# Moving the first score maxima, the order of key and query loads, and the order of products in a projection

### Which function is being tuned?

```
x = batch + attention(layernorm(batch))
qkv = xn @ (sigma_param / sigma * W_qkv)        # sigma = c W d, spectral norm
att = softmax(causal(q @ k.T * 16 ** -0.5))
attention = (att @ v) @ (sigma_param / sigma * W_proj)
```

### What does the change do?

`EARLY` is the table of maxima. It had 0 and 2 behind the halves of step 2 (chunk 1), 4 and 4 in step 3 (chunk 2), 5 and 5 in step 4 (chunk 3); it now has none in step 2 and 5 in each half of steps 3 and 4. SyncE issued the query loads at the end of step 0, after a wait for the query store; it now does both in step 1, behind the loads of chunk 0's keys and ahead of the store of chunk 0's keys. The projection of queries and keys now runs its four products with the high part of x first, and waits for the low part only ahead of the last two.

```diff
@@ -81,7 +81,7 @@
 FILL = (NFIRST - 3, *range(NFIRST - 1, NFIRST + 1 + AHEAD))
 PROLOGUE = NFIRST + 1 + AHEAD
 
-EARLY = {2: (0, 2), 3: (4, 4), 4: (5, 5)}
+EARLY = {3: (5, 5), 4: (5, 5)}
 MAX0 = sum(map(sum, EARLY.values()))
 assert MAX0 == FIRST
 
@@ -537,12 +537,12 @@
                 sp.wait_ge(s_klo, n * KC + 1)
                 if c != "q":
                     first_group(n * KC, c)
+                if n == QSEQ + 1:
+                    stored(QSEQ * KC)
+                    load_queries(0)
                 store_split(n * KC)
                 sp.wait_ge(s_klo, n * KC + 2)
                 store_split(n * KC + 1)
-                if c == "q":
-                    stored(n * KC)
-                    load_queries(0)
 
             for i in range(KC, 2 * KC):
                 stored(i)
@@ -1017,15 +1017,20 @@
             def project(n, m):
 
                 w0 = 0 if n == QSEQ else D
+                xt_hi, xt_lo = xt[n % XTR]
+                pe.wait_ge(s_xhi, n + 1)
                 pe.wait_ge(s_wlo, min(n, 1) + 1)
-                pe.wait_ge(s_xlo, n + 1)
                 if n > 0:
 
                     pe.wait_ge(s_klo, (n - 1) * KC + m + 1)
                 ms = slice(w0 + m * P, w0 + (m + 1) * P)
                 for k in range(KC):
-                    mm = three(pk[m], wq_hi[:, k, ms], wq_lo[:, k, ms], xt[n % XTR][0][:, k, :], xt[n % XTR][1][:, k, :],
-                               k == 0, k == KC - 1)
+                    pe.matmul(pk[m], wq_hi[:, k, ms], xt_hi[:, k, :], start=(k == 0), stop=False)
+                    pe.matmul(pk[m], wq_lo[:, k, ms], xt_hi[:, k, :], start=False, stop=False)
+
+                pe.wait_ge(s_xlo, n + 1)
+                for k in range(KC):
+                    mm = pe.matmul(pk[m], wq_hi[:, k, ms], xt_lo[:, k, :], start=False, stop=(k == KC - 1))
                 mm.then_inc(s_k, 1)
 
             def project_values(i, half):
```

### Where does the old version spend its time?

The page is one execution under the profiler, slowest core; times in us unless marked ns, Lnnn a source line. Parts: engine busy times, 40 slices in busy tenths (PEclk is TensorE's granted clock), DMA queues, the critical chain, the costliest instruction groups (busy, mean ns, idle before and its releaser), DMA issues.

```text
span 397.4 us, 7461 instructions; the slowest of 8 cores (392.3 to 397.4 us)
## 1 busy us (share of the span) xinstructions
PE 369.9 (93%) x2757; PEld 295.1 (74%) x2759; DVE 268.4 (68%) x648; ACT 224.7 (57%) x401; POOL 152.6 (38%) x226
## 2 busy tenths in 40 slices
PE   0676999999999999999999999999999999999996
PEld 0565766455565464554478999999999999999996
DVE  2583665898888989927346887586956779475443
ACT  3683454367777777768857754636345463553331
POOL 9462071144514543551156492131332304322231
PEclk9998899999999999999999999999999999999999
DMA  7885749369612002030054000000000000000000
GB/s 186 194 185 181 235 127 192 66 186 235 136 40 82 2 2 80 3 141 20 2 132 202 2 2 2 0 2 0 2 2 0 2 2 0 2 2 26 2 2 26
DMA packets 14218, 26.89 MB, mean 68 GB/s; under 512 B 3307, under 2 KB 7766, under 8 KB 13782
## 3 DMA queue, kind: packets, MB, share of 16 engines
q1 hardware_dynamic: 13558, 26.24, 24.7%
q10 hardware_dynamic: 624, 0.18, 0.4%
HBM read 19.01 MB, written 5.78 MB: 62 GB/s over the span
## 4 chain that ended last, share of the span: by engine, by line
PE 69%; DVE 13%; ACT 6%; DMA 5%; issue 4%; SPq 2%; POOL 0%; ACTq 0%; DVEq 0%
PE bank L1106 8%; PE ps L994 8%; PE ps L995 8%; PE ps L996 8%; PE bank L1149 6%; PE bank L994 5%; PE ps L1126 5%; PE bank L996 5%; PE bank L995 5%; DVE part L1421 4%; PE ps L1129 3%; DMA xs<-xk_in 2%; PE bank L1152 2%; DMA q_split<-kst 2%; DVE hf L1664 1%
## 5 line engine op out<-in xcount | busy, mean ns | idle before, releaser
L994 PE MATMUL ps<-xtf,whi 128*128 128x256 f32 x320 | 91.3, 285 | 1.4 <-DVE hf L1664 1.4
L996 PE MATMUL ps<-xtf,w_lo 128*128 128x256 f32 x320 | 90.6, 283 | 0.0
L995 PE MATMUL ps<-xtf,whi 128*128 128x256 f32 x320 | 90.6, 283 | 0.0
L754 POOL TENSOR_TENSOR hh<-hf,hh 128x512 fp32r<-128x512 f32 x30 | 39.4, 1312 | 105.8 <-ACT hh L970 105.8
L1106 PE MATMUL bank<-kp,qp 97*128 97x512 f32 x144 | 59.3, 438 | 5.6 <-DMA kp<-kst 3.4
L970 ACT ACTIVATE hh<-hf 128x512 fp32r<-128x512 f32 x40 | 25.3, 632 | 66.7 <-DVE hf L1664 66.6
L994 PEld LDWEIGHTS ps<-xtf,whi 128*128 128x128 f32 x320 | 61.2, 191 | 2.1 <-POOL w_lo L640 1.0
L995 PEld LDWEIGHTS ps<-xtf,whi 128*128 128x128 f32 x320 | 61.3, 191 | 0.0
L996 PEld LDWEIGHTS ps<-xtf,w_lo 128*128 128x128 f32 x320 | 61.2, 191 | 0.0
L1664 DVE SCALAR_TENSOR_TENSOR hf<-ps,b,sil 128x256 f32<-128x256 f32 x80 | 35.0, 478 | 33.6 <-PE ps L996 20.6
L1421 DVE TENSOR_REDUCE part<-bank 128x1 f32<-128x512 f32 x84 | 53.2, 685 | 6.4 <-PE bank L1106 6.2
(11 more groups left out here) (222 smaller groups left out, 698.0 us busy)
## 6 DMA issues: line engine op xcount, KB each, us to landing
w_raw<-wffn_in SPq DMA_DIRECT2D x10, 768.0 KB, 6.8
k_split<-kst SPq DMA_DIRECT2D x8, 512.0 KB, 3.1
kp<-k_split SPq DMA_DIRECT2D x6, 512.0 KB, 14.7
xs<-xk_in SPq DMA_DIRECT2D x4, 512.0 KB, 10.2
qp<-q_split SPq DMA_DIRECT2D x24, 64.0 KB, 3.7
kp<-kst SPq DMA_DIRECT2D x24, 64.0 KB, 2.0
kp<-k_split SPq DMA_DIRECT2D x3, 384.0 KB, 7.2
q_split<-kst SPq DMA_DIRECT2D x2, 512.0 KB, 7.0
```

Of the source, the lines that this page charges most:

```text
L754: pool.tensor_tensor(hh[u % HRING][1][:, :, :], hf[u % 2][:, :, :], hh[u % HRING][0][:, :, :].bitcast(f32), ALU.subtract).then_inc(s_hlo, 1)
L994: pe.matmul(out_ap, lh, rh, start=start, stop=False)
L995: pe.matmul(out_ap, lh, rl, start=False, stop=False)
L996: return pe.matmul(out_ap, ll, rh, start=False, stop=stop)
```

### How long did it take before?

| what | value |
|---|---|
| time, median of 3 runs | 397.51 us (397.46 to 399.56) |
| the profiled execution's own time | 399.15 us |
| span of its slowest core (core 2) | 397.4 us |
| spans of the 8 cores | 392.3 to 397.4 us |
| TensorE matmuls, busy | 369.9 us (93%) |
| VectorE busy | 268.4 us (68%) |
| ScalarE busy | 224.7 us (57%) |
| GpSimd busy | 152.6 us (38%) |
| TensorE busy in 30 to 40 us | 6.62 us of 10 |
| TensorE busy in 40 to 50 us | 9.14 us of 10 |
| TensorE busy in 80 to 110 us | 29.91 us of 30 |

### Did it help?

The kernel needs nearly the same time, 0.42% less.

The changed kernel took 396.66 us, the median of 19 runs (395.53 to 398.7), beside 398.4 us for the kernel before in as many runs on the same chips. The ratio is 0.9958, with a 95% interval of 0.9942 to 0.9974: a gain of some 1.7 us. The profiled execution took 396.24 us, and its slowest core spans 394.5 us. Executions in which one die ran over 1% longer at a lower clock are left out of all ratios and means here.

The account below looks back on a forecast made before the run. At 20 to 60 us no single engine was taken as full; the key loads set the pace. The terms 6.2 + 1.0 - 3.0 gave a gain of 4.2 us, so 393.3 us, range 390.8 to 396.6.

Parts of the forecast that it names:

- That removes the gap and, I expect, the low clock: 6.2 us.: Before the first score products: earlier key loads remove TensorE's 3.38 us gap and 2.8 us of slow matmuls, 6.2 us gained.
- Three microseconds given back: Behind chunks 2 and 3: packed maxima wait for low parts and a staging buffer freed late; 3 us lost.
- the strongest way to the other side: TensorE fills three banks, stands 3 to 4 us for VectorE's first maximum, clock falls, projections held up; about 399 us.
- One microsecond from the order of products: In the projections: the new order fills most waits of about 1 us for x's low part; 1 us gained.
- The rest is carried to the end: Behind 60 us: a chain on TensorE and VectorE simply starts earlier, so the 4.2 us gain reaches the end.

### Why was the prediction wrong?

The forecast was 393.3 us, 4.2 us less than the 397.51 us then known; measured was a gain of 0.42% (interval 0.26% to 0.58%), some 1.7 us, at 396.66 us.

**The main cause.** Without a new wait that it brought itself, the change is worth 4.8 us, and this wait takes 3.1 us back. Five maxima behind the first half of chunk 2's projection stand, on VectorE, behind the low part of the keys and the low part of the next x, which they don't need. TensorE filled its three banks and waited 2.15 to 2.58 us on every core, and on every core its clock then fell to the lower level for a while. With VectorE's maxima moved ahead of these two passes and all else as in the change, the wait was 0.39 us, the clock stayed full, and the kernel took 393.6 us, 0.9879 of before (0.9857 to 0.9900) against 0.9958 for the change.

**"That removes the gap and, I expect, the low clock: 6.2 us."** The forecast booked 6.2 us for this: the gap of 3.38 us ahead of the first score products and 2.8 us of slow matmuls behind it. This step failed, and it is the term of the sum that was too large. The gap of 3.38 us for the first keys was removed. The low clock wasn't: the slowest core after had 0.91 and 0.75 in the two stretches from 30 to 50 us, behind the new wait. But the term was too large even without that wait. Ahead of what is given back the sum had 6.2 + 1.0 = 7.2 us, and the kernel with the maxima moved ahead, with a full clock and next to no wait, gained 4.8. The 6.2 us were read from the slowest core of one execution. In that execution only cores 0 and 2 had a gap of over 3 us; the other six waited 1.77 us or less, and cores 1 and 3 had no wait for keys, a full clock, and ended at 393.9 and 393.2 us beside 397.4. Over the eight cores, the time from the first staging copy to the power iteration was 37.07 us before, 37.05 after, and 33.74 with the maxima ahead.

**Three microseconds given back.** The forecast took these off for the maxima packed behind chunk 2. The mechanism was right, it was even spelt out: the first maxima must wait for the low parts, and the staging buffer comes free late. The size came out too, 3.1 us of the medians (3.3 us of the mean stretch), but in part by luck, since the 3 us held no loss of clock. On average over the cores the wait was 2.0 us more than with the maxima ahead, and the slower matmuls behind it cost another 1.7; on the slowest core these were 2.2 and 2.3 us. The forecast named a clock loss behind this wait only as the strongest way to the other side, with a wait of 3 to 4 us and 399 us in the end. That way is what happened, with a shorter wait. The kernel did not end slower than before, since all of it together was still worth more than the wait took back.

**One microsecond from the order of products.** The forecast counted 1 us for running the products with the high part of x first. The size was right: in the profiles of all kernels the first staging copy came 0.9 us earlier on average with the new order of products (16.8 to 17.4 us) than with the old (17.9 to 18.1). But it is worth something only with the new order of loads: alone the new products gave a ratio of 1.0017 (0.9999 to 1.0034), as TensorE stood up to 5.08 us for the keys; the loads alone gave 0.9987 (0.9966 to 1.0009); both with the old table of maxima 0.9947 (0.9929 to 0.9965).

**The rest is carried to the end.** This held: from the power iteration to the last instruction all cores of both kernels took 339.2 to 339.7 us.

What stays open: on the cores of the change the first staging copy comes between 15.6 and 18.3 us, and no run here shows what sets that spread. Nor do the 4.8 us divide into one share for each part. In the mean span of the eight cores the new order of loads alone took off 1.1 us and the new order of products alone added 0.9; both together took off 2.2, and with the packed maxima, placed ahead of the two low parts, 4.7.

### What carries over to other kernels?

On a kernel of several cores, read the wait that a change removes on every core and not on the slowest alone: here core 2 had 3.38 us of it and two cores had none. When items are packed at one place of an in-order list, look at what stands ahead of them in the lists of both engines; a pass that they don't need can cost its length and, where TensorE idled 2 us and more for it here, a stretch at half clock as well. Making one stage earlier only lengthens the wait behind it, while what the next stage really waits for comes no earlier: the new order of products alone stretched the wait for the keys to 3.41 to 5.08 us.

### What did the runs show of the hardware?

A wait of a given length did not decide about the clock. In the kernel before, TensorE stood 1.77 us on core 5 and its clock was 0.83 in 30 to 40 us, while core 6 stood 1.66 us and kept 1.00. With the old table of maxima in the changed kernel, core 5 stood 1.77 us and had 0.83 in 30 to 40 us, while core 4 stood 2.45 us and kept 1.00 from 30 to 50 us. In the change all eight cores, with 2.15 to 2.58 us, lost clock.

Counted from each core's own first instruction, the cores come to the same early work at different times, and waits absorb part of it. Before, the first staging copies came at 16.80 to 19.23 us and the first key loads were issued at 28.11 to 30.07. The wait for the keys went roughly with the distance between the two: 12.4 and 12.5 us on cores 0 and 2, which stood over 3 us; 11.3 and 11.4 on cores 7 and 5, which had the earliest copies (16.80) and stood 1.35 and 1.77; 10.0 and 9.6 on cores 1 and 3, which stood not at all.
